# Keys of heads 2 to 7 in four groups, head 2 ahead of the second chunk of queries, in a decoder layer on 8 cores

### What is the reference?

```python
def attn(x):                       # x is the normalised input
    q = (x @ Wq.T) -> (b, 32, t, 16);  k, v = (x @ Wk.T), (x @ Wv.T) -> (b, 8, t, 16)
    q, k = rope(q), rope(k);  k, v repeated 4 times
    logits = q @ k.T / 4, causal
    return softmax(logits) @ v @ Wo.T
def ffn(x):
    return (silu(x @ Wg.T) * (x @ Wu.T)) @ Wd.T
x = x + attn(layernorm(x))
x = x + ffn(layernorm(x))
```

### What does the change do?

The keys of heads 2 to 7 are fetched in four groups (2; 3; 4 and 5; 6 and 7) with a semaphore each, in place of one group with one semaphore. The group of head 2 is issued between the store and the load of the second chunk of queries, the others behind that load. The first score matmul of each head waits for its own group.

```diff
-        k_in = [sem(f"k_in{late}") for late in range(2)]
+        k_in = [sem(f"k_in{piece}") for piece in range(5)]
...
-        HEADS_LOADED = [slice(1, 2), slice(2, NKV)]
+        HEADS_LOADED = [slice(1, 2), slice(2, 3), slice(3, 4), slice(4, 6), slice(6, NKV)]
+        HEADS_OF = [None, 0, 1, 2, 3, 3, 4, 4]
...
-            def load_k(late):
-                heads = HEADS_LOADED[late]
+            def load_k(piece):
+                heads = HEADS_LOADED[piece]
                 for c in range(HALVES):
                     sp.wait_ge(k_stored[c], 16)
                 row = 0
                 for terms in TERMS:
                     src = (k_dram.rearrange("n d r t -> (d r) n t") if terms == PARTS else
                            k_dram[:, :, 0, :].rearrange("n d t -> d n t"))[:, heads, :]
-                    sp.dma_start(k_stack[row:row + terms * HD, heads, :], src).then_inc(k_in[late], 16)
+                    sp.dma_start(k_stack[row:row + terms * HD, heads, :], src).then_inc(k_in[piece], 16)
                     row += terms * HD
...
             load_k(0)
             store_q(1)
+            load_k(1)
             load_q(1)
-            load_k(1)
+            for piece in range(2, len(HEADS_LOADED)):
+                load_k(piece)
             store_q(2)
...
                     if n:
-                        pe.wait_ge(k_in[n > 1], 16 * PARTS)
+                        pe.wait_ge(k_in[HEADS_OF[n]], 16 * PARTS)
                         pe.wait_ge(stack_done, n)
```

### What did one profiled run look like?

The page is one execution under the profiler, slowest core; times in us unless marked ns, Lnnn a source line. Parts: engine busy times, 40 slices in busy tenths (PEclk is TensorE's granted clock), DMA queues, the critical chain, the costliest instruction groups (busy, mean ns, idle before and its releaser), DMA issues.

```text
span 198.4 us, 3847 instructions; the slowest of 8 cores (193.3 to 198.4 us)
## 1 busy us (share of the span) xinstructions
PE 166.3 (84%) x1388; PEld 111.7 (56%) x1388; DVE 121.4 (61%) x279; ACT 103.7 (52%) x219; POOL 86.2 (43%) x130
## 2 busy tenths in 40 slices
PE   5379986899407998959999996989679999999993
PEld 4267765586102443314344342555379999999992
DVE  2389698696714494965769956934843555664222
ACT  3389536815401687735597776665574444343121
POOL 8892579302060263462054627645000555666300
PEclk9999999999955999985999999999979999999998
DMA  5998000574880013449092950484200451000002
GB/s 126 280 288 285 2 5 0 191 147 113 158 141 1 1 43 94 116 128 297 21 241 85 241 184 3 143 229 132 85 3 0 106 134 41 0 0 2 3 0 106
DMA packets 21728, 20.71 MB, mean 104 GB/s; under 512 B 2461, under 2 KB 16285, under 8 KB 21709
## 3 DMA queue, kind: packets, MB, share of 16 engines
q1 hardware_dynamic: 21520, 20.42, 37.7%
q10 hardware_dynamic: 189, 0.04, 0.1%
HBM read 18.32 MB, written 2.10 MB: 103 GB/s over the span
## 4 chain that ended last, share of the span: by engine, by line
PE 55%; DMA 16%; DVE 8%; POOL 6%; issue 6%; SPq 5%; ACT 3%; ACTq 0%; POOLq 0%
PE banks L1394 17%; PE banks L1264 8%; PE banks L1406 8%; PE banks L1287 7%; PE banks L1237 7%; DMA k_stack<-k_rows_dram 6%; DMA q_stack<-neg_max_t 4%; DMA x_in<-in_x_keys 3%; DMA q_rows_dram<-q_parts 3%; PE banks L1305 2%; SPq L407 2%; DVE stats L865 2%; PE banks L1267 1%; SPq L398 1%; PE banks L1293 1%
## 5 line engine op out<-in xcount | busy, mean ns | idle before, releaser
L964 DVE CUSTOM_DVE_ANT_0 masked<-banks,mask 128x1024 bf16<-128x1024 f32 (+3 forms) x64 | 46.3, 752 | 21.6 <-PE banks L1237 21.3
L724 ACT ACTIVATE probs<-banks 128x512 f32<-128x512 f32 (+3 forms) x88 | 42.8, 524 | 31.7 <-PE banks L1267 26.3
L1264 PE MATMUL banks<-q_stack,k_stack 115*128 115x512 bf16 (+1 forms) x96 | 32.1, 350 | 4.5 <-DMA q_stack<-neg_max_t 3.0
L1237 PE MATMUL banks<-k_stack,q_stack 112*128 112x512 bf16 (+1 forms) x96 | 27.2, 354 | 10.3 <-DMA k_stack<-k_rows_dram 8.2
L1394 PE MATMUL banks<-xn_hi,up_hi 128*128 128x256 f32 (+1 forms) x88 | 25.5, 290 | 0.1
L1394 PE MATMUL banks<-xn_lo,up_hi 128*128 128x256 f32 (+1 forms) x88 | 25.4, 288 | 0.0
L1394 PE MATMUL banks<-xn_hi,up_lo 128*128 128x256 f32 (+1 forms) x88 | 25.3, 288 | 0.0
L1287 PE MATMUL banks<-probs,v_all 128*32 128x256 f32 (+7 forms) x448 | 24.7, 305 | 0.0
L584 POOL CAST wd_hi<-wd_raw 128x512 fp32r<-128x512 f32 (+1 forms) x8 | 9.7, 1211 | 29.6 <-PE banks L1406 29.6
L1264 PEld LDWEIGHTS banks<-q_stack,k_stack 115*128 115x128 bf16 x96 | 9.5, 99 | 22.1 <-ACT probs L724 9.5
L1237 PEld LDWEIGHTS banks<-k_stack,q_stack 112*128 112x128 bf16 x96 | 8.6, 104 | 19.5 <-DMA k_stack<-k_rows_dram 8.5
(11 more groups left out here) (158 smaller groups left out, 340.6 us busy)
## 6 DMA issues: line engine op xcount, KB each, us to landing
up_raw<-in_wgu_t SPq DMA_DIRECT2D x10, 512.0 KB, 6.2
wd_raw<-in_wd_t SPq DMA_DIRECT2D x10, 256.0 KB, 3.0
x_in<-in_x_keys SPq DMA_DIRECT2D x8, 256.0 KB, 6.9
q_rows<-q_rows_dram SPq DMA_DIRECT2D x8, 192.0 KB, 3.7
k_stack<-k_rows_dram SPq DMA_DIRECT2D x2, 576.0 KB, 9.4
w_raw<-in_wqkv_t SPq DMA_DIRECT2D x1, 1024.0 KB, 10.8
wo_raw<-in_wo_t SPq DMA_DIRECT2D x4, 256.0 KB, 3.8
k_rows_dram<-k_parts SPq DMA_DIRECT2D x2, 384.0 KB, 3.2
```

The source lines that it names most:

```text
L724: act.activation(probs[:, (NS * n + j) % PRING, at:at + cols], ring_ps[i % ERING][:, 0:cols], ACT.Exp, scale=SCALE).then_inc(ring_read, 1)
L964: dve.tensor_tensor_reduce(masked[:, i % MRING, 0:w], max_ps[:, b0:b0 + w], mask[:, SEQ - w:], 1.0, NEG, ALU.add, ALU.max, maxima[:, n % 2 ...
L1237: mm = pe.matmul(max_ps[:, b0 + k0:b0 + k1], q_stack[s][0:STACK, g * GCOLS:(g + 1) * GCOLS], k_stack[0:STACK, n, k0:k1], start=True, stop= ...
L1264: mm = pe.matmul(ring_ps[i % ERING][:, at:at + cols], k_stack[0:STACKM, n, t * P:(t + 1) * P], q_stack[s][0:STACKM, q0:q0 + cols], start=T ...
```

### How fast was the old version?

| | before |
|---|---|
| time, median of 3 runs | 199.43 us (197.96 to 201.12) |
| profiled execution, slowest core (core 3) | 198.4 us |
| spans of the eight cores | 193.3 to 198.4 us |
| TensorE matmul busy | 166.3 us, 84% |
| VectorE, ScalarE, GpSimd busy | 121.4, 103.7, 86.2 us |
| share of the chain that ended last: TensorE, DMA | 55%, 16% |
| of that, DMA `k_stack<-k_rows_dram` | 6% |
| TensorE busy, granted clock, 48 to 52 us | 2.98 us, 1.00 |
| 52 to 56 us | 0.71 us, 0.75 |
| 56 to 60 us | 0.00 us, 0.50 |
| 60 to 64 us | 3.11 us, 0.50 |

### What happened to the run time?

Faster: a run takes 3.4% less time than it did.

| | before | after |
|---|---|---|
| time, median of 4 runs | 199.71 us (197.96 to 201.12) | 192.64 us (190.78 to 194.12) |
| ratio, with 95% interval | | 0.9659 (0.9596 to 0.9721) |
| profiled execution, slowest core | 198.4 us (core 3) | 191.4 us (core 0) |
| TensorE matmul busy | 166.3 us, 84% | 166.1 us, 87% |
| share of DMA in the chain that ended last | 16% | 11% |

The kernel is 7 us faster. TensorE's busy time is the same to 0.2 us, so what went is nearly all time in which it stood still. The profiled slowest cores are 7.0 us apart too. Some executions come out slower as a whole, often with the cores of one die at a lower clock; the medians in this document count them, the ratios and their intervals leave them out, so that a ratio can differ from that of two medians.

What follows compares the result with a forecast made beforehand. The prediction took TensorE to be held where the change acts by the transfer of keys for head 2. It summed 199.4 - 5.9 (stop) - 1 (clock) + 1 (negated maxima) = 193.5 us, range 190.5 to 197.0.

Steps and rivals of the forecast that it cites:

- The stop shortened by 5.9 us, head 2 from 60.9 to 55.0 us: TensorE ahead of head 2: its own key group ends the wait, scores start near 55.0 us, gain 5.9 us.
- the queries come 1.5 us later: Second chunk's queries, which then hold head 2: the 224 KB of keys ahead of them delay them an estimated 1.5 us.
- All keys in near 61 us: Fetch of keys: all should be in near 61 us, heads come about 9 us apart, so no later head waits.
- A loss of 1 us to the negated maxima of head 1: Small transfer of head 1's negated maxima: it now meets the key traffic, costing 1 us.
- A gain of 1 us from the clock, out of 2 us if it held: TensorE after the stop: about 2 us if the clock holds; 1 us counted, since about 2 us of stop remain.
- The gain reaches the end: Stages behind the heads: fed by issues that move along with the heads, so the gain should reach the end, 193.5 us.
- The two terms that were to cancel: Clock after the stop, 1 us gained, against head 1's negated maxima meeting key traffic, 1 us lost.
- The rival that ends within 2%: Queries and maxima queue behind the keys 2 to 3 us more, clock falls at each stop: 197 us; chance within 2% 0.18.

Runs made afterwards that it cites:

- two groups: The kernel after the change with heads 3 to 7 in one group with one semaphore in place of three; 193.3 us median against 198.88, ratio 0.977.

### Why was the prediction nearly right?

The forecast was 193.5 us (190.5 to 197.0) from 199.4 us before; 192.64 us was measured, from 199.71. The main cause of the gain is the end of one wait: TensorE stood still for 7.2 to 9.2 us on all cores, because the first scores of head 2 needed one semaphore that only the keys of all six later heads filled. With four groups this stop is 0.7 to 2.6 us and head 2 starts at 54.1 us on average in place of 60.7. With the keys of head 2 issued behind the queries again, and all else as after the change, the kernel took 192.0 us, so the groups and their semaphores carry the gain; the new order alone, with the one group of before, gave 198.98 us against 198.88.

Of the 6.6 us, about half is the wait for one head in place of six, and the other half keys that are in sooner as a whole. The prediction had only the first half.

Step by step:

- **The stop shortened by 5.9 us, head 2 from 60.9 to 55.0 us: right in size, and partly by luck.** The slowest core measured 54.87 us. The prediction had the queries come 1.5 us later, behind the 224 KB of keys; on that core they were copied at 53.21 us, where it was 53.09 on the slowest core before. What filled the time instead was 1.2 us of maxima of head 1 that VectorE works off behind the copy before banks come free. The prediction left these out, and the two errors nearly cancel. The keys ahead of the queries do delay them, but only against the same four groups issued behind them: 52.4 us in place of 51.4 on average. Before the change the copy came at 52.8 us, although no keys of head 2 stood ahead of it.
- **All keys in near 61 us: this step failed.** With head 2 made to wait for all four groups, its scores started at 56.8 to 58.0 us, and on core 0 the DMA share fell to 0.01 from 56 us on. The prediction took the 11.6 us landing of the six-head fetch as if it were the price of the bytes. On the slowest core after the change the slowest fetch landed in 5.4 us, and its stretches from 50 to 56 us moved 193 to 227 GB/s, where on the slowest core before the stretches from 52 to 58 us moved 146 to 182. The change thus has a second source, which the prediction didn't see: with the full wait left in, the kernel still took 0.978 of before.
- **A loss of 1 us to the negated maxima of head 1, held up by the key traffic: this did not come.** On the slowest core the traffic was over near 56 us and their transfer was issued at 60.2 us; the unit that needs them had no idle time before it. It is a consequence of the step above.
- **A gain of 1 us from the clock, out of 2 us if it held: about right on average, but not on the slowest core.** In the kernel before, with extra matmuls put into the stop, the clock stayed up and head 3 followed head 2 after 8.3 us instead of 10.5, so the low clock costs some 2.1 us there. After the change it takes 9.0 us on average, a gain of 1.4 us. But the core that ends last took 10.9 us, more than the 9.9 us of the slowest core before: its clock fell as well.
- **The gain reaches the end: right.** On the slowest cores head 2 starts 6.0 us sooner, the first matmul of the feed-forward 6.8 us (140.1 for 146.9), the end 7.0 us.

The two terms that were to cancel became a gain of 1.4 us on an average core and no loss. The 0.9 us between forecast and result can't be put down to them, though: the single executions after the change lie between 190.8 and 194.1 us. The rival that ends within 2% had queries and maxima both held up by 2 to 3 us. For the queries that is what happens, and more of it, when all six heads are issued ahead of them in one group: stops of 5.3 to 8.6 us and 198.98 us.

What stays open is why the same bytes land sooner in four groups than in one. Most of it isn't the earlier issue of the keys of head 2: counting the last issue and its time to landing, the last keys are in at 60.6 us on average before, at 58.2 with four groups in the old order, and at 57.2 after the change. So cutting gives some 2.4 us and the earlier place 1.0. It isn't gaps between transfers either, as the last section shows. No run varied the shape of a fetch by itself.

### What carries over to other kernels?

A semaphore that stands for several consumers' data makes the first one wait for the last byte; give the first consumer its own group before moving anything in the queue. Moving a large transfer forward without cutting it only handed the wait to what is queued behind it: here the queries, for which VectorE then waited 7.7 us on one core. When a long landing time is used to say when data is in, remember that it belongs to that transfer under that traffic: here the same keys in four groups let their reader go 3.4 us sooner.

### What did the runs show of the hardware?

In one group the fetch of the same keys kept the DMA engines at least as busy as in four, and moved fewer bytes in that time. These are the stretches from 50 to 56 us of the slowest core of the kernel before, and then of the slowest core with four groups in the old order (the last two columns are the busy share of the 16 DMA engines and GB/s):

```profile
50.00:56.00 6.00, 2.22 (x12) 0.88 (x12) 3.94 (x14) 2.17 (x4) 0.58 (x3) 0.83 0.90 167
```

```profile
50.00:56.00 6.00, 3.77 (x23) 1.39 (x21) 4.84 (x16) 2.77 (x5) 1.49 (x6) 0.91 0.84 202
```

Over all eight cores, in the same stretch:

| keys of heads 2 to 7 | DMA share | GB/s | GB/s over share |
|---|---|---|---|
| one group, behind the queries (before) | 0.93 | 169 | 181 |
| one group, ahead of the queries | 0.87 | 161 | 185 |
| two groups | 0.84 | 170 | 201 |
| four groups, behind the queries | 0.73 | 185 | 253 |
| four groups, head 2 ahead (after) | 0.84 | 203 | 243 |

By core the last column is 158 to 206 before and 228 to 260 after the change. The whole kernel moves 20.71 MB either way, in 21728 packets before and 21872 after. So the six-head fetch was not slow because engines stood idle: the same bytes took more of their time. What makes them take more isn't shown.

The length of a stop alone did not tell whether TensorE's clock fell. After the change it fell behind stops of 2.48 us (core 0), 2.60 us (core 4) and 1.26 us (core 7, granted clock 0.72 from 52 to 56 us), and stayed at 1.00 behind one of 2.30 us (core 2). Here are the stretches of core 2 after the change, and then those of core 7 (the third column from the end is the granted clock):

```profile
52.00:56.00 4.00, 1.70 (x14) 0.73 (x15) 2.88 (x10) 1.52 (x4) 0.70 (x4) 1.00 0.93 203
56.00:60.00 4.00, 4.00 (x47) 1.50 (x40) 3.48 (x9) 2.02 (x7) 2.77 (x6) 1.00 0.02 5
```

```profile
52.00:56.00 4.00, 2.74 (x15) 1.01 (x16) 3.46 (x12) 1.63 (x5) 1.57 (x6) 0.72 0.93 224
56.00:60.00 4.00, 4.00 (x36) 1.25 (x36) 2.52 (x5) 1.57 (x5) 1.62 (x3) 0.85 0.02 3
```

TensorE of core 7 was busy for longer from 52 to 56 us (2.74 us against 1.70), partly because it ran slowly, and had the lower clock. The Trainium skill ("TensorE: Matmul & The Clock Gate", "Part 1: The HAM clock gate") says that the gate goes by how busy TensorE has lately been, and that the number of slow matmuls at the start of one and the same kernel differs from run to run. That is about the clock's rise at the start; what this trace shows is the fall in the middle, where equal programs on eight cores came out both ways as well. The core that ended last after the change was one whose clock had fallen: 191.4 us against 184.6 to 187.6 us for the others. The fall behind this stop doesn't explain all of that, as cores 4 and 7 had one too and ended at 187.2 and 185.1 us; on core 0 the clock fell once more, to 0.72 on average from 82 to 88 us.
